# First attention of an eight-layer block: scores of four head pairs at once, split copies, reordered loads and unread products

### What does this kernel compute?

```python
DIM, HEADS, DIM_HEAD, LATENT, SCALE = 128, 16, 8, 32, 8 ** -0.5
# x: (2, 256, 128) on each core
xn = _layernorm(x)
q = xn @ Wq + bq
latent = xn @ Wl + bl               # 32 columns
k, v = latent @ Wk + bk, latent @ Wv + bv
# 16 heads of 8 columns, over all 256 tokens of a sequence
attn = _softmax(q @ k^T * SCALE)
x = x + (attn @ v) @ Wo + bo
# then: six layers of windowed attention and feed-forward, one state-space
# layer, two more layers of windowed attention; the diff doesn't touch them
```

### What was edited?

Loads: `x` and the four weight matrices come first on SyncE's queue; `ident`, the biases `a_b` and `headmask` go by ScalarE's queue. TensorE's first wait is for `ident` alone. It then computes 8 products `ident` by `ident` into `sc[1]` that nothing reads, 6 more after the transposes of `x`, and 3 more after those of the normalised tile. ScalarE computes one small exponential before anything else. The latent projection goes ahead of that of the queries. TensorE's step takes four groups in place of two: scores of all four (four row groups), values of the four before, transposes of the four. ScalarE does the four pairs of exponentials and then the copies of groups 2 and 3, VectorE the four maxima and then the copies of groups 0 and 1. The conversion of `ident` to bf16 moves from VectorE's start into the loop. The values now lie one step of four behind, instead of two.

```diff
@@ block.sync
-            for dst, src in ((ident, "c_ident"), (upper, "c_upper"), (strict, "c_strict"), (headmask, "c_headmask")):
+            for dst, name in ((a_wl, "Wl"), (a_wq, "Wq"), (a_wk, "Wk"), (a_wv, "Wv")):
+                sp.dma_start(dst[:], A[name]).then_inc(s.a_in, 16)
+            sp.dma_start(a_bv[:], a["L0_attn_bv"]...).then_inc(s.c_in, 16)
+            sp.dma_start(a_wo[:], A["Wo"]).then_inc(s.c_in, 16)
+            for dst, src in ((upper, "c_upper"), (strict, "c_strict")):
                 sp.dma_start(dst[:], a[src]).then_inc(s.c_in, 16)
-            for dst, src in ((a_wl, A["Wl"]), (a_wq, A["Wq"]), (a_wk, A["Wk"]), (a_wv, A["Wv"]), (a_b, a["a_cols"])):
-                sp.dma_start(dst[:], src).then_inc(s.a_in, 16)
...
@@ block.scalar
-            act.wait_ge(s.a_in, 112)
+            act.dma_start(ident[:], a["c_ident"]).then_inc(s.id_in, 16)
+            act.dma_start(a_b[:], a["a_cols"]).then_inc(s.hm_in, 16)
+            act.dma_start(headmask[:], a["c_headmask"]).then_inc(s.hm_in, 16)
+            act.wait_ge(s.pool_step, 1)
+            act.activation(act_first[:], minus_half[:], ACT.Exp)
...
-            for n in range(0, T * A_GROUPS + 4, 2):
-                if n >= 4:
-                    a_pT_even(n - 4)
-                if n < T * A_GROUPS:
-                    a_exp(n)
-                    a_exp(n + 1)
+            for m in range(2 * T):
+                for r in range(4):
+                    a_exp(4 * m + r)
+                for r in range(2, 4):
+                    a_pT_copy(4 * m + r)
@@ block.vector
-            for n in range(0, T * A_GROUPS + 4, 2):
-                if n >= 4:
-                    a_pT_odd(n - 3)
-                if n < T * A_GROUPS:
-                    a_max(n)
-                    a_max(n + 1)
-                if n >= A_GROUPS + 6 and n % A_GROUPS == 6:
-                    a_norm(n // A_GROUPS - 1)
+            for m in range(2 * T):
+                for r in range(4):
+                    a_max(4 * m + r)
+                for r in range(2):
+                    a_pT_copy(4 * m + r)
+                if m == 0:
+                    dve.tensor_copy(identb[:], ident[:]).then_inc(s.identb_ready, 1)
+                if m >= 2 and m % 2 == 0:
+                    a_norm(m // 2 - 1)
@@ block.tensor
-            pe.wait_ge(s.c_in, 64)
-            pe.wait_ge(s.a_in, 112)
+            def keep_busy(n):
+                for _ in range(n):
+                    mm(sc[1][:, 0:P], ident[:], ident[:])
+
+            pe.wait_ge(s.id_in, 16)
+            keep_busy(8)
             pe.wait_ge(s.x_in, 16)
             turn_tiles(turn[0], lambda t: xin[:, t, :]).then_inc(s.e_turned, 1)
+            keep_busy(6)
             pe.wait_ge(s.e_ready, 1)
             turn_tiles(turn[1], lambda t: ln_h[:, t, :]).then_inc(s.e_back, 1)
+            keep_busy(3)
             pe.wait_ge(s.e_out, 1)
...
-            def a_scores(n):
-                t, half = n // A_GROUPS, n % A_GROUPS // A_BANKS
-                if n >= A_BANKS:
-                    pe.wait_ge(s.a_p, n - A_BANKS + 2)
+            def a_scores(m):
+                t, half = m // 2, m % 2
+                if m >= 1:
+                    pe.wait_ge(s.a_p, 4 * m)
                 for i in range(2):
-                    for k in (n, n + 1):
-                        r = slice(A_ROWS * (k % A_BANKS), A_ROWS * (k % A_BANKS + 1))
-                        last = mm(a_sc[k % A_BANKS][:, i * S:(i + 1) * S], a_qm[r, 2 * half + i, t * P:(t + 1) * P],
+                    for k in range(4):
+                        r = slice(A_ROWS * k, A_ROWS * (k + 1))
+                        last = mm(a_sc[k][:, i * S:(i + 1) * S], a_qm[r, 2 * half + i, t * P:(t + 1) * P],
                                   a_k[r, (t // 2) * S:(t // 2 + 1) * S])
-                last.then_inc(s.a_s_full, 2)
+                last.then_inc(s.a_s_full, 4)
+
+            def a_turn(m, r):
+                n = 4 * m + r
                 pe.wait_ge(s.a_p, n + 1)
-                if n >= 2:
-                    pe.wait_ge(s.a_pT_dve if n % 2 else s.a_pT_st, n // 2)
+                if r >= 2:
+                    pe.wait_ge(s.a_pT_dve, 2 * m + r - 1)
+                elif m >= 1:
+                    pe.wait_ge(s.a_pT_st, 2 * m + r - 1)
...
-            for n in range(0, T * A_GROUPS + 6, 2):
-                if n < T * A_GROUPS:
-                    a_scores(n)
-                if 2 <= n < T * A_GROUPS + 2:
-                    a_turn(n - 2)
-                    a_turn(n - 1)
-                if n >= 8 and n % 4 == 0:
-                    a_values(n // 4 - 2)
+            for m in range(2 * T):
+                a_scores(m)
+                if m >= 1:
+                    a_values(m - 1)
+                for r in range(4):
+                    a_turn(m, r)
+            a_values(2 * T - 1)
+            pe.wait_ge(s.c_in, 64)
```

More of the change, by code:

```diff
@@ L153, in __init__ @@
         self.c_in = sem("s_c_in")
+        self.id_in = sem("s_id_in")
+        self.hm_in = sem("s_hm_in")
         self.x_in = sem("s_x_in")
@@ L167, in __init__ @@
         self.e_out = sem("s_e_out")
-        self.a_q_full = sem("s_a_q_full")
-        self.a_l_full = sem("s_a_l_full")
-        self.a_k_full = sem("s_a_k_full")
+        self.a_lqk_full = sem("s_a_lqk_full")
         self.a_v_full = sem("s_a_v_full")
-        self.a_q_st = sem("s_a_q_st")
-        self.a_l_st = sem("s_a_l_st")
-        self.a_k_st = sem("s_a_k_st")
+        self.a_lqk_st = sem("s_a_lqk_st")
         self.a_v_st = sem("s_a_v_st")
@@ L285, in build @@
         bprob, bprobT = pbuf[0:2], pbuf[2:6]
+        act_first = sb("act_first", [P, T])
         a_nmax = [sb(f"a_nmax{i}", [P, 2]) for i in range(A_BANKS)]
@@ L422, in _ @@
             sp.dma_start(xin[:], x_dram).then_inc(s.x_in, 16)
-            for dst, src in ((ident, "c_ident"), (upper, "c_upper"), (strict, "c_strict"), (headmask, "c_headmask")):
+            for dst, name in ((a_wl, "Wl"), (a_wq, "Wq"), (a_wk, "Wk"), (a_wv, "Wv")):
+                sp.dma_start(dst[:], A[name]).then_inc(s.a_in, 16)
+            sp.dma_start(a_bv[:], a["L0_attn_bv"].rearrange("(o n) -> o n", o=1).to_broadcast([P, P])).then_inc(s.c_in, 16)
+            sp.dma_start(a_wo[:], A["Wo"]).then_inc(s.c_in, 16)
+            for dst, src in ((upper, "c_upper"), (strict, "c_strict")):
                 sp.dma_start(dst[:], a[src]).then_inc(s.c_in, 16)
-            for dst, src in ((a_wl, A["Wl"]), (a_wq, A["Wq"]), (a_wk, A["Wk"]), (a_wv, A["Wv"]), (a_b, a["a_cols"])):
-                sp.dma_start(dst[:], src).then_inc(s.a_in, 16)
-            sp.dma_start(a_bv[:], a["L0_attn_bv"].rearrange("(o n) -> o n", o=1).to_broadcast([P, P])).then_inc(s.a_in, 16)
-            sp.dma_start(a_wo[:], A["Wo"]).then_inc(s.a_in, 16)
             for dst, src in ((m_win, "m_win"), (m_cw, "m_cw"), (m_nw, "m_nw"), (m_init, "m_init")):
@@ L510, in _ @@
             link = Chain(pool, s.pool_step)
+            link(pool.memset(minus_half[:], -0.5))
             pool.memset(hT[:], 0.0).then_inc(s.zeroed, 1)
@@ L513, in _ @@
             pool.memset(kT[:, :, :, 0:PAD], 0.0).then_inc(s.zeroed, 1)
-            link(pool.memset(minus_half[:], -0.5))
             link(pool.memset(rcs[:, 3 * BS:7 * BS + P], 0.0))
@@ L616, in copy @@
                 return act.activation(out_, in_, ACT.Copy)
-            act.wait_ge(s.a_in, 112)
+            act.dma_start(ident[:], a["c_ident"]).then_inc(s.id_in, 16)
[3 more added lines that the diff above has]
+            act.activation(act_first[:], minus_half[:], ACT.Exp)
             act.wait_ge(s.e_back, 1)
             copy(xnT[:], turn[1][:]).then_inc(s.e_out, 1)
[L622 to L627, removed]
+            act.wait_ge(s.hm_in, 32)
+            act.wait_ge(s.a_lqk_full, 1)
+            act.activation(a_lat, proj[1][0:LATENT, :], ACT.Identity, bias=a_b[0:LATENT, 3:4]).then_inc(s.a_lqk_st, 1)
+            act.wait_ge(s.a_lqk_full, 2)
+            act.activation(a_q, proj[0][:], ACT.Identity, bias=a_b[:, 0:1]).then_inc(s.a_lqk_st, 1)
+            act.wait_ge(s.a_lqk_full, 3)
+            act.activation(a_k, sc[0][:], ACT.Identity, bias=a_b[:, 1:2]).then_inc(s.a_lqk_st, 1)
             def a_exp(n):
@@ L635, in a_exp, with a_pT_copy @@
                 last.then_inc(s.a_p, 1)
-            def a_pT_even(n):
+            def a_pT_copy(n):
                 act.wait_ge(s.a_pt, n + 1)
@@ L641, in a_pT_even @@
                     act.wait_ge(s.a_o_full, n // 4 - 1)
-                copy(a_pT[n % 8], turn[0][:]).then_inc(s.a_pT_st, 1)
-            for n in range(0, T * A_GROUPS + 4, 2):
-                if n >= 4:
-                    a_pT_even(n - 4)
-                if n < T * A_GROUPS:
-                    a_exp(n)
-                    a_exp(n + 1)
+                copy(a_pT[n % 8], turn[n % 2][:]).then_inc(s.a_pT_st, 1)
+            for m in range(2 * T):
[3 more added lines that the diff above has]
+                    a_pT_copy(4 * m + r)
             def layers(c, before):
@@ L837, in layer_norm @@
```

(49 more changed lines are left out.)

### What does the profiler show before the change?

One profiled execution on the slowest core, in us unless ns is written; L12 is line 12 of the kernel. 1 busy time (PEld: TensorE's weight loads), 2 busy tenths in 40 slices (PEclk: granted clock), 3 DMA queues, 4 the chain that ended last, 5 costly groups with the idle time before them and its releaser, 6 DMA issues.

```text
span 785.8 us, 24330 instructions; the slowest of 8 cores (776.2 to 785.8 us)
## 1 busy us (share of the span) xinstructions
PE 654.9 (83%) x10002; PEld 451.0 (57%) x10002; DVE 505.4 (64%) x1067; ACT 404.3 (51%) x726; POOL 415.9 (53%) x767
## 2 busy tenths in 40 slices
PE   3998478999979899999989979989658756988985
PEld 1676325666656666667666656666535623666663
DVE  2446557787768777777867757866336644666752
ACT  1446125665646566565747555746227213566552
POOL 3000167867684768686857766756027017457430
PEclk9999879999999999999999999999879767999997
DMA  6200041111152115212421332111030030000000
GB/s 164 68 3 2 23 152 44 37 50 36 44 170 50 36 44 170 53 34 74 156 57 30 95 108 71 37 43 40 5 87 21 1 82 7 1 1 2 1 3 13
DMA packets 29998, 41.53 MB, mean 53 GB/s; under 512 B 5656, under 2 KB 19008, under 8 KB 29120
## 3 DMA queue, kind: packets, MB, share of 16 engines
q1 hardware_dynamic: 29888, 39.98, 18.3%
HBM read 22.13 MB, written 0.26 MB: 28 GB/s over the span
## 4 chain that ended last, share of the span: by engine, by line
PE 63%; DVE 15%; ACT 8%; issue 7%; POOL 6%; SPq 1%; DMA 1%; POOLq 0%; DVEq 0%; ACTq 0%
PE proj L1127 17%; PE acc L1127 11%; PE sc L1127 10%; PE turn L1127 6%; PE ops L1127 6%; PE turn L1250 3%; PE turn L1349 3%; PE turn L1298 2%; DVE ssq L928 2%; DVE rcs L934 2%; PE turn L1177 2%; DVE rcs L935 2%; PE acc L1131 2%; ACT oT L616 1%; ACT pbuf L616 1%
## 5 line engine op out<-in xcount | busy, mean ns | idle before, releaser
L1127 PE MATMUL proj<-wqkv,hT 128*128 128x512 f32 x336 | 186.0, 644 | 15.3 <-DVE rcs L935 9.5
L562 POOL TENSOR_TENSOR rcs<-rcs 128x512 f32<-128x512 f32 x112 | 141.8, 1272 | 87.1 <-DVE rcs L935 85.9
L575 POOL TENSOR_TENSOR rcs<-rcs,inv 128x512 f32<-128x512 f32 x112 | 114.8, 1049 | 1.6
L928 DVE TENSOR_REDUCE ssq<-region 128x8 f32<-128x512 f32 x112 | 75.8, 676 | 50.1 <-ACT region L667 28.7
L667 ACT ACTIVATE region<-proj 128x512 f32<-128x512 f32 x112 | 66.9, 597 | 51.7 <-PE proj L1127 51.4
L1127 PEld LDWEIGHTS proj<-wqkv,hT 128*128 128x128 f32 x336 | 55.2, 199 | 40.9 <-DVE rcs L935 19.5
L935 DVE TENSOR_TENSOR rcs<-proj,rots 128x512 f32<-128x512 f32 x112 | 76.3, 681 | 0.0
L934 DVE TENSOR_TENSOR rcs<-proj,rots 128x512 f32<-128x512 f32 x112 | 76.3, 681 | 0.0
L1250 PE MATMUL turn<-ident,rcs 128*128 128x128 f32 x448 | 66.1, 282 | 9.3 <-POOL rcs L575 9.2
L1250 PEld LDWEIGHTS turn<-ident,rcs 128*128 128x128 f32 x448 | 53.0, 144 | 34.1 <-POOL rcs L575 17.6
L616 ACT ACTIVATE oT<-turn 128x512 f32<-128x512 f32 x72 | 43.2, 600 | 56.6 <-PE turn L1349 55.8
(11 more groups left out here) (201 smaller groups left out, 1358.1 us busy)
## 6 DMA issues: line engine op xcount, KB each, us to landing
v_win<-v_tile SPq DMA_DIRECT2D x96, 130.0 KB, 2.4
wqkv<-in_L0f_wqkv SPq DMA_DIRECT2D x6, 1536.0 KB, 8.1
v_win<-v_tile SPq DMA_DIRECT2D x72, 65.0 KB, 2.1
wo<-in_L0f_wo SPq DMA_DIRECT2D x6, 512.0 KB, 9.6
w<-in_L0f_w SPq DMA_DIRECT2D x6, 341.0 KB
wqkv<-in_L1f_wqkv SPq DMA_DIRECT2D x2, 768.0 KB, 7.5
rows<-in_lb_rows SPq DMA_DIRECT2D x6, 128.0 KB, 4.0
w<-in_L0f_w SPq DMA_DIRECT2D x6, 128.0 KB
```

What stands on the lines that cost most here:

```text
L562: pool.tensor_tensor(rc[k % 4], rc[k % 4], rs[k % 4], ALU.add).then_inc(c.summed, 1)
L575: pool.tensor_tensor(v, v, f, ALU.mult).then_inc(c.roped, 1)
L928: dve.tensor_reduce(ssq[:, u % 2, 8 * j:8 * j + 8], sq[k % 2].rearrange("p (h d) -> p h d", d=HD), AX_X, ALU.add).then_inc(c.sum_ready, 1)
L1127: return pe.matmul(o, l, r, start=start, stop=stop, skip_group_check=True)
```

### What were the times without the change?

| what | before |
|---|---|
| median of 3 runs (range) | 792.09 us (791.63 to 792.89) |
| profiled execution, slowest core | span 785.8 us |
| spans of the 8 cores | 776.2 to 785.8 us |
| PE, DVE, ACT busy over the span | 83%, 64%, 51% |
| `xnT` copied, by the chain | 14.26 us |
| first product into `sc` of the scores' stretch | 22.55 us |
| last product with the values ends | 87.18 us |
| PE, DVE, ACT busy in 50 to 60 us | 9.11, 6.27, 4.81 of 10 us |
| maximum, copy on VectorE, copy on ScalarE of a group | 685, 686, 615 ns |
| `x` and `ident`, issue to landing | 3.4, 2.9 us |
| granted clock of core 0, 34 to 38 us and 38 to 40 us | 0.50, 1.00 |

### What did the forecast say?

The first attention's stretch, ending at 87.18 us, bounds the span: eight steps take 48 us from 16 us, tail 3, ending near 69, 18 us earlier if warm, 12 if partly cold. 17 taken, 775 us predicted, range 768 to 784.

### Faster or slower?

Faster: a run takes 3.3% less time than it did.

| | before | after |
|---|---|---|
| median (range) | 792.49 us (791.63 to 794.74, 4 runs) | 764.7 us (762.07 to 767.02, 4 runs) |
| after over before, 95% interval | | 0.9665 (0.9637 to 0.9693) |
| profiled execution, slowest core | span 785.8 us | span 765.2 us |
| busy PE, DVE, ACT over the span | 83%, 64%, 51% | 84%, 66%, 53% |
| scores start, mean of 8 cores | 21.7 us | 15.5 us |

The prediction was 775 us with a range of 768 to 784: the direction was right, the gain was 27.8 us where 17 were forecast. Of the 27.8 us between the medians, 21.9 us lie ahead of the first windowed layer: 6.2 us in the start and 15.7 us in the loop over the groups. The rest, some 6 us, lies behind.

What follows compares the result with a forecast made beforehand.

Steps and rivals of the forecast that it cites:

- Everything behind the first attention's stretch waits for it: First attention: its stretch ends at 87.18 us, all behind needs its result, so its saving, taken as 17 us, leaves the span.
- the sum: First attention: eight steps take 48 us from 16 us, tail 3; stretch ends near 69 us, 18 us earlier if warm.
- The start: Before first scores: `xnT` at about 11 us (14.26 before), scores 5 us later, not 8; some 6 us saved.
- The clock: Cold 20 us stretch: unread products from 3.5 us bring the faster level before the scores, shrinking it by its half-speed work.
- 12 us if partly cold: First attention: faster clock only with the first dense values products, half the clock's saving kept; stretch ends 12 us earlier.
- A step of 5.9 to 6.1 us: Attention loop: four groups about 5.9 to 6.1 us against 6.98: scores 1.1, first maximum 0.7, four maxima, two copies, last transposes.
- The way in which it ends slower: Attention loop: four-wide step serialises at 9.2 us, eight take 74 us against 64.6, about 796 us; chance of slower 0.04.

### Why was the prediction right in direction and too small?

The main cause of the 28 us is the new loop of the first attention. With the old loop put back into the new kernel, it took 776.6 us instead of 764.7; with the new loop put alone into the old kernel, that fell from 792.5 to 776.4 us. In both settings the loop, from the first scores to the first write of the next layer's input (means of the cores), was 15 us shorter (75.7 to 60.8, and 74.9 to 60.1 us).

What the loop gave, by the chains of the profiled cores, of which these rows are of the kernel before:

```profile
22.55 0.64 PE sc L1127 x2
...
43.41 1.18 PE proj L1127 x8
...
83.50 3.68 PE acc L1127 x128
```

A step of four groups takes 5.65 us in place of 6.98; over the last 22 groups that is 7.3 us. The first ten groups take 16.3 us (two steps of 13.44 together and half of 5.65) in place of 20.9 (22.55 to 43.41); and the tail, with the values one four behind in place of two, 2.7 us less. Together that is 14.6 us. The first ten groups are where TensorE runs at 1.2 GHz, and how long it does so goes with the loop: until 38 to 44 us in the kernel before, 28 to 33 with the new loop alone, 33 to 37 with the new start and the old loop, 21 to 24 in the kernel after. That this shorter stretch is all of the 4.6 us is argued, not shown. Of the loop's gain 5.8 us are due to the fourfold overlap of the scores: confined to two row groups, in the same order of steps, the eight products took 1.92 us instead of 1.06, a step 6.49, and the next layer's input came 5.8 us later.

Point by point:

- *Everything behind the first attention's stretch waits for it, so its savings, 17 us, come off the span.* This is the step that failed, in both of its parts. It put the change of the time behind at nothing without a reason. From the first write of the windowed layers' input to the end the mean core took 687.1 us before (784.6 - 97.5, mean span of seven runs; 685.6 on another chip) and 681.4 after, 4 to 6 us less, though in the two traced executions alone it was 684.7 and 682.7. And the stretch itself gave 22.6 us on the profiled cores, not 17 (see *the sum*). The two make up the 10 us by which the time missed 775. Delayed by 23.3 us with 104 further unread products, the new kernel took 790.6 us, 26 more, so what is behind the stretch is not worth the same at every moment.
- *The start: `xnT` at about 11 us, scores 5 us later.* Right: 10.6 and 15.5 us as means of the cores. The unread products held up the transposes to 7.1 us as forecast. Without them the scores began at 16.7 us, against 21.7 before, so some 5 of the 6.2 us saved come from the loads, the waits, the earlier table load and the latent first; no run separated these.
- *The clock.* Half right. The unread products did raise it (438 ns for one of the first eight, 223 for one of the next), between 6.5 and 10 us. But between the first scores and the first transposes TensorE fell back, and it was at 1.2 GHz until 21 to 24 us on all cores. Without the 17 products the first layer's input came only 1.8 us later. "12 us if partly cold" was too dear: the first two steps took 6.74 and 6.70 us against 5.65, some 2 us for the lower level.
- *A step of 5.9 to 6.1 us.* The chain was named nearly rightly, scores, maxima and copies of VectorE, last transposes, but of the two copies only the first stands in it; its size was 5.65 us. Four maxima in a row take 0.63 us from one to the next (1.88 for three), not the 0.69 of one alone.
- *The sum.* Its own terms, 16 + 48 + 3, give 67 us; it said 69. On the profiled core the values ended at 14.6 + 47.3 + 2.7 = 64.6 us: its scores began 1.4 us sooner (the first of the eight cores), the eight steps, two of them slow ones, were 0.7 us shorter, the tail 0.3. The other 3 us are 2 of adding up and 1 taken off for a partly cold stretch. So it took 17 us where its terms gave 20 and the trace 22.6.
- *The way in which it ends slower, all work of a step in a row.* Did not come: the values lie under the maxima and exponentials, and the step on two row groups, the worst of those with steps of four, took 6.49 us, not 9.2.

On scores the Trainium skill, TensorEngine Tiling (Array Packing), section Key Properties, says that tiles operate independently and can load weights and multiply in parallel. The traces agree: eight products on four row groups took 1.06 us, on two 1.92.

### What stays open: the layers behind

Where the time of the layers behind changes can be read from the writes of the windowed layers' input (`hT`), one for each layer and sequence. As means of the 8 cores, the interval between the fourth and fifth write went from 44.6 to 39.4 us, that between the sixth and seventh from 35.7 to 44.3, and that between the tenth and eleventh from 40.7 to 36.4, with most others between 36 and 39. The long ones hold a load of weights, but so do some of 36 us. These three changes nearly cancel: from the first write to the twelfth it took 406.6 us before and 408.4 after. From the twelfth to the thirteenth it went from 135.9 to 132.1 us, all of it in the first 55 us, where the last of the six windowed layers is at work and not yet the state-space layer; from there to the end it was 142.4 and 142.5. So in the two traced executions the net change behind the stretch, 2 us less, comes from that interval. The tables by stretch, first of the kernel before, then of the one after (window, its length, busy us with the number of instructions for PE, PEld, which are weight loads, DVE, ACT and POOL, then the granted clock, the DMA engines' busy share and GB/s):

```profile
225.00:230.00 5.00, 4.38 (x148) 2.94 (x147) 5.00 (x12) 3.80 (x7) 4.07 (x5) 1.00 0.96 345
230.00:235.00 5.00, 1.53 (x8) 1.25 (x8) 1.06 (x2) 0.72 (x2) 3.88 (x14) 0.97 0.31 97
```

```profile
205.00:210.00 5.00, 3.51 (x113) 2.36 (x111) 5.00 (x11) 4.01 (x6) 4.33 (x4) 1.00 1.00 310
210.00:215.00 5.00, 1.86 (x39) 1.51 (x40) 0.52 (x1) 0.01 (x1) 3.75 (x16) 0.63 0.34 102
...
285.00:290.00 5.00, 4.40 (x59) 2.88 (x62) 4.43 (x13) 3.81 (x8) 4.41 (x5) 1.00 0.82 261
290.00:295.00 5.00, 1.16 (x113) 0.99 (x101) 2.37 (x4) 1.84 (x2) 3.52 (x10) 0.82 0.86 270
```

In these three places the DMA engines are 0.82 to 1.00 busy for 5 us and TensorE has a hole behind it; in the kernel after its granted clock falls there (0.63 in the first hole). Elsewhere such a load leaves no hole: in the kernel before the DMA engines were 0.90 busy from 300 to 305 us, and TensorE 4.62 of the next 5 us. In which layers this happens and how long it lasts differs from kernel to kernel, over runs in which no instruction of those layers was changed: from the end of the stretch to the end they took 678 to 687 us. Within one kernel the mean span of the cores stays within 1 to 4 us to either side. With the start delayed by 23.3 us the three intervals were 40.1, 36.3 and 41.4 us, nearer to the kernel before; with the new loop alone they were as before (44.4, 35.6, 40.7), with the old loop in the new kernel as after (38.1, 44.2, 36.1), so it is not the moment of the start alone that decides. A load of weights that stands in the queue ahead of the next copies of the values would explain the holes, but no run moved that load, so this is argued and not shown, and why the new start falls on the better side is not settled.

### What carries over to other kernels?

If a product uses one of four row groups, give TensorE four independent ones with nothing between: in the old loop the pairs, with transposes between them, took 1.09 us each, all four together 1.06, and confined to two row groups a step was 0.8 us longer. When an engine is the chain of a step, count its instructions back to back (0.63 us), not one alone (0.69). When a change moves the start of later layers that load while they compute, leave room in the range for them: here 678 to 687 us for the same instructions.

### What did the runs show of the hardware that was not expected?

- TensorE overlapped products on different row groups even where they are not neighbours in its list: with all four products of the first two groups ahead of those of the other two, the second pair still started 30 ns after the first, and the eight took 1.1 us.
- A fully occupied TensorE stayed at 1.2 GHz. In the kernel before, core 0, whose rows show the clock from 20 us on (table by stretch, columns as in the tables on the layers behind):

```profile
26.00:30.00 4.00, 4.00 (x20) 2.81 (x18) 2.08 (x4) 1.88 (x6) 0.00 (x0) 0.50 0.00 0
30.00:34.00 4.00, 4.00 (x20) 2.85 (x18) 2.08 (x4) 2.15 (x6) 0.00 (x0) 0.50 0.00 0
...
38.00:40.00 2.00, 2.00 (x62) 1.74 (x52) 0.00 (x0) 0.16 (x1) 0.00 (x0) 1.00 0.00 0
```

TensorE did eight transposes and four products of scores in turn, without a gap and at half its clock, and rose only with the products of the values. With the old loop behind a warm start the same happened from 17.65 to 34.66 us. The Trainium skill, TensorE: Matmul & The Clock Gate, section Part 4: PE-mode transpose, says that the full clock does not engage for transposes. These two traces agree; in the kernel after, core 0 rose between 20 and 22 us, within sixteen transposes in a row (18.2 to 21.9 us) and with no product with the values yet, which does not fit it so simply. No run here separated transposes from scores on few rows.
- The granted clock column of a profile says 1.00 until its first change is recorded: the profiled core of before, whose first change is recorded at 43.6 us, shows 1.00 at 10 to 20 us, where a product of 512 columns took 1142 ns, against 644 ns at the same column later on. Durations of one form of product were the better witness.
